# An embedding and CIN kernel: order of the first stores, of GpSimd's gathers and of the tile turns

## The diff under test

Pair 1 is stored on its own right after pair 0, and both are loaded before the rest of tile 0 is stored. POOL gathers all of tile 1 first, then makes pair 3's products, and only then begins with tile 2: 8 gathers in each of the steps of pairs 3 to 6, 9 from pair 7 on until all are made. The ids for a chunk of gathers are loaded in an order to match. ACT sorts a tile's rows at the beginning of the step in which it is turned, no longer in the step before. PE turns tile 1 in group 1 of step 5 (before: group 2), the other tiles in group 2 (before: group 1). Layer 1 stays in one piece, in group 2, up to step 7 (before: step 6). 8 of 28 warming matmuls ahead of layer 2 and the 12 in step 5 are gone.

```diff
--- before.py
+++ after.py
@@ -57,7 +57,6 @@
 PIECES = ([(FIELDS * b, TURN * b, FIELDS - TURN * b) for b in range(BLOCKS)]
           + [(FIELDS * (b + 1) - TURN * b, 0, TURN * b) for b in range(1, BLOCKS)] + [(P128, 0, SHIFT[-1])])
 STORES = len(PIECES)
-GATHER_LEAD = 2
 DVE_PAIRS = 3
 MT = FIELDS // 4
 GROUP = 4
@@ -68,11 +67,12 @@
 PICKED = 19
 
 
-WARM_START, WARM_PICKED, WARM_LAYER2, WARM_STEP5 = 16, 20, 28, 12
+WARM_START, WARM_PICKED, WARM_LAYER2 = 16, 20, 20
 
 TOWER1_IN_STEP = {PAIRS + 1: {3: 0}, PAIRS + 2: {1: 1}, PAIRS + 3: {3: 2}, PAIRS + 4: {1: 3}}
 HALF = BATCH // 2
 H1_PAIR = 27
+SECOND_DONE = 7
 
 
 def field_order(sizes):
@@ -211,7 +211,7 @@
         rows_spread = sem("rows_spread")
         rows_sorted = sem("rows_sorted")
         tile_turned = sem("tile_turned")
-        first_stored = sem("first_pair_stored")
+        first_stored = [sem(f"pair{t}_stored") for t in range(2)]
         lines_ready = sem("lines_ready")
         x0_turned = sem("x0_turned")
         rot0_spread = sem("rot0_spread")
@@ -356,9 +356,7 @@
                 if tile > 0 and tile < TILES and j == 0:
                     store_lines(tile)
                     wait_stored(tile)
-                if t == 1:
-                    wait_stored(0)
-                if 0 < t < PAIRS:
+                if 1 < t < PAIRS:
                     if t >= SLOTS:
                         load_x4(t)
                     load_xb(t, 0)
@@ -367,19 +365,29 @@
                     load_xb(t, 1)
                     if DVE_PAIRS <= t < SLOTS:
                         load_x4(t)
-
-                nxt = tile + 2
-                if nxt < TILES:
-                    sp.wait_ge(gathered[j], 16 * TPC * (nxt - 1))
-                    load_ids(nxt, j)
+                if t > 1:
+                    load_ids_ahead(t)
+
+            def load_ids_ahead(t):
+
+                chunk = t + 2 * PPT - 1
+                if chunk < PPT * TILES:
+                    sp.wait_ge(gathered[chunk % PPT], 16 * TPC * (chunk // PPT - 1))
+                    load_ids(chunk // PPT, chunk % PPT)
 
             sp.wait_ge(lines_ready, 1)
-            for piece in PIECES[0:STORES:2]:
-                store_piece(sp, 0, 0, 1, piece).then_inc(first_stored, 16)
-            sp.wait_ge(first_stored, 16 * STORES)
-            for part in range(2):
-                load_xb(0, part)
-            store_lines(0, 1)
+            for t in range(2):
+                for piece in PIECES[0:STORES:2]:
+                    store_piece(sp, 0, t, t + 1, piece).then_inc(first_stored[t], 16)
+            for t in range(2):
+                sp.wait_ge(first_stored[t], 16 * STORES)
+                load_xb(t, 0)
+                if t > 0:
+                    load_x4(t)
+                load_xb(t, 1)
+            store_lines(0, 2)
+            load_ids_ahead(1)
+            wait_stored(0)
             steps(step)
             sp.wait_ge(y_ready, 2)
             sp.dma_start(y_out, y_sb).then_inc(y_stored, 16)
@@ -388,13 +396,16 @@
 
         @block.gpsimd
         def _(pool):
-            def gather(tile, c):
-
-                pool.wait_ge(ids_loaded[c], 16 * tile)
-                wait(pool, rows_sorted, tile - 1)
-
-                pool.sem_inc(gather_let_go, 1)
-                for n in range(TPC * c, TPC * (c + 1)):
+            def gather(count, first):
+
+                for at in range(first, min(first + count, FIELDS * TILES)):
+                    tile, n = at // FIELDS, at % FIELDS
+                    c = n // TPC
+                    if n == 0:
+                        wait(pool, rows_sorted, tile - 1)
+                    if n % TPC == 0:
+                        pool.wait_ge(ids_loaded[c], 16 * tile)
+                        pool.sem_inc(gather_let_go, 1)
                     pool.indirect_dma_start(
                         out=rows[:, tile % 2, n, :], out_offset=None, in_=tables[n],
                         in_offset=bass.IndirectOffsetOnAxis(ap=ids_sb[:, n:n + 1], axis=0),
@@ -453,18 +464,17 @@
                     pool.tensor_tensor(z1[:, slot, 0:L1_FULL, :],
                                        x4[:, slot, :].unsqueeze(1).broadcast_to([P128, L1_FULL, COLS]),
                                        xb[:, s, 0:L1_FULL, :], ALU.mult).then_inc(z1_ready, 1)
-                ahead = PPT * (tile + 1) + j + GATHER_LEAD
-                if ahead < PPT * TILES:
-                    gather(ahead // PPT, ahead % PPT)
+                if t >= DVE_PAIRS:
+                    early, late = min(t, SECOND_DONE) - DVE_PAIRS, max(t - SECOND_DONE, 0)
+                    gather(TPC if t < SECOND_DONE else TPC + 1, 2 * FIELDS + TPC * early + (TPC + 1) * late)
                 for n in range(2):
                     lag = 4 + 2 * n
                     i, jj = tile + (j - lag) // PPT, (j - lag) % PPT
                     if not isinstance(i, int) or 0 <= i < TILES:
                         dim_sum(n, i, jj)
 
-            for c in range(GATHER_LEAD):
-                gather(1, c)
-            steps(step)
+            gather(FIELDS, FIELDS)
+            steps(step, first=1)
 
 
         @block.scalar
@@ -536,6 +546,7 @@
                 p = PPT * tile + j
                 t1, t2 = p - 2, p - 4
                 if turn_in(p):
+                    sort_rows(turn_in(p))
                     copy_lines(turn_in(p))
                 if in_range(t1):
                     relu(0, tile + (j - 2) // PPT, (j - 2) % PPT, l1_done, t1 + 1, acc1, True)
@@ -548,8 +559,6 @@
                     spread(1, t2, j, 1)
                 if in_range(p - 1):
                     squares(p - 1)
-                if turn_in(p + 1):
-                    sort_rows(turn_in(p + 1))
                 parts = tower1_parts(p)
                 for g in parts:
                     if g < GROUPS - 1:
@@ -570,9 +579,10 @@
             nc.scalar.activation(x4[:, 0, :], x0_ps, ACT.Copy).then_inc(x0_ready, 1)
             act.wait_ge(lines_ready, 1)
             for piece in PIECES[1:STORES:2]:
-                store_piece(act, 0, 0, 1, piece).then_inc(first_stored, 16)
-            act.wait_ge(x0_ready, 1)
+                store_piece(act, 0, 0, 1, piece).then_inc(first_stored[0], 16)
             squares(0)
+            for piece in PIECES[1:STORES:2]:
+                store_piece(act, 0, 1, 2, piece).then_inc(first_stored[1], 16)
 
             relu(0, 0, 0, l1_done, 1, acc1, True)
             spread(0, 0, 0, 0)
@@ -823,17 +833,15 @@
                 if in_range(p - 3) or in_range(p - 5):
                     wait(pe, r_ready[1], min(p - 4, PAIRS) if isinstance(p, int) else p - 4)
                     wait(pe, r_ready[2], p - 6)
-                if isinstance(p, int) and p == PPT + 1:
-                    keep_warm(WARM_STEP5, turned)
                 for g in range(GROUPS):
 
-                    if p < PPT + 3:
+                    if p < 2 * PPT:
 
                         if g == 2:
                             layer1(p - 2, j % 2)
                     elif g < GROUPS - 1 and in_range(p - 2):
                         layer1(p - 2, j % 2, range(2 * g, min(2 * g + 2, L1_TILES)))
-                    if turn_in(p) and g == (2 if p == PPT + 1 else 1):
+                    if turn_in(p) and g == (1 if p == PPT + 1 else 2):
                         turn(turn_in(p))
                     if in_range(p - 3) and in_range(p - 5):
                         both_layers(p, j % 2, g)
```

## What the kernel has to compute

```python
e = jnp.stack([tbl_n[ids[:, n]] for n in range(32)], axis=1)      # 1024 x 32 x 16
x0 = xk = e
for W in (W0, W1, W2):                                            # 32 x hk_1 x 64
    xk = jax.nn.relu(jnp.einsum('bmd,bhd,mhk->bkd', x0, xk, W))
    outs.append(jnp.sum(xk, axis=2))
h = jnp.concatenate([jnp.concatenate(outs, axis=1), dense_ctx], axis=1)
h = jnp.maximum(h @ W_top1 + b_top1, 0.0)
h = jnp.maximum(h @ W_top2 + b_top2, 0.0)
y = h @ W_top3
```

## Where the time went without the edit

| what | value |
|---|---|
| median time | 672.45 us |
| profiled execution: time, span | 675.45 us, 673.6 us |
| DVE busy | 588.0 us (87%) |
| PE busy | 610.6 us (91%) |
| POOL busy | 441.8 us (66%) |
| ACT busy | 330.3 us (49%) |
| DVE products, L668 | x256, 564.3 us busy, 41.5 us idle before them |
| PE, layers 2 and 3, L796 | x1920, 443.3 us busy, 24.9 us idle |
| POOL gathers, L398 | x224, 217.0 us busy, 63.5 us "issue" between them |
| POOL products, L453 | x29, 132.1 us busy, mean 4556 ns |
| mean granted TensorE clock | 0.975 of full speed |

### Its profile

One profiled execution on the slowest core, in us unless ns is written; L12 is line 12 of the kernel. 1 busy time (PEld: TensorE's weight loads), 2 busy tenths in 40 slices (PEclk: granted clock), 3 DMA queues, 4 the chain that ended last, 5 costly groups with the idle time before them and its releaser, 6 DMA issues.

```text
span 673.6 us, 8608 instructions
## 1 busy us (share of the span) xinstructions
PE 610.6 (91%) x3130; PEld 259.2 (38%) x3130; DVE 588.0 (87%) x289; ACT 330.3 (49%) x579; POOL 441.8 (66%) x354
## 2 busy tenths in 40 slices
PE   6849676899999999999999999999999999999998
PEld 6724322233333333333333333333333333333453
DVE  5548919399999999999999999999999999999920
ACT  0304432455555555555556555665555555554512
POOL 7777773888888888887888788877841624220210
PEclk9989969799999999999999999999999999999999
DMA  9597138434744554446443744356444533100000
GB/s 296 155 284 233 8 68 298 137 122 104 223 141 144 140 191 130 134 161 199 145 145 131 232 145 144 130 149 215 138 136 109 213 125 132 63 1 0 2 1 0
DMA packets 49069, 93.05 MB, mean 138 GB/s; under 512 B 12753, under 2 KB 35745, under 8 KB 40706
## 3 DMA queue, kind: packets, MB, share of 16 engines
q1 hardware_dynamic: 41074, 90.38, 40.7%
q0 software_dynamic: 7584, 1.96, 3.1%
q10 hardware_dynamic: 368, 0.16, 0.1%
HBM read 82.75 MB, written 9.70 MB: 137 GB/s over the span
## 4 chain that ended last, share of the span: by engine, by line
DVE 55%; PE 20%; issue 8%; POOL 5%; DVEq 0%; POOLq 0%
DVE z L668 55%; PE acc_l L796 12%; POOL rows L398 3%; POOL z L453 2%; PE acc_l L781 2%; PE acc_l L807 1%; PE xk L759 1%; PE turned L817 1%; PE turned L759 1%; PE acc_l L759 1%; PE acc_l L747 0%; PE acc_l L748 0%; PE turned L747 0%; PE xk L902 0%; PE turned L748 0%
## 5 line engine op out<-in xcount | busy, mean ns | idle before, releaser
L668 DVE TENSOR_TENSOR z<-xb,xk 128x2048 f32<-128x2048 f32 x256 | 564.3, 2277 | 41.5 <-PE acc_l L796 18.5
L796 PE MATMUL acc_l<-z,w_sb 128*64 128x512 f32 x1920 | 443.3, 603 | 24.9 <-DVE z L668 24.8
L398 POOL DMA_INDIRECT rows<-tbl,ids_sb x224 | 217.0, 969 | 64.9 <-issue 63.5
L796 PEld LDWEIGHTS acc_l<-z,w_sb 128*64 128x64 f32 x1920 | 149.0, 138 | 275.5 <-issue 275.3
L453 POOL TENSOR_TENSOR z<-x,xb 128x2048 f32<-128x2048 f32 x29 | 132.1, 4556 | 73.9 <-DMA xb<-wheel 60.9
L519 ACT ACTIVATE xk<-r 32x512 f32<-32x512 f32 x256 | 151.6, 592 | 15.3 <-DVE z L668 11.5
L501 ACT ACTIVATE r<-acc_l 64x256 f32<-64x256 f32 x72 | 27.3, 379 | 209.4 <-PE acc_l L781 191.9
L781 PE MATMUL acc_l<-z,w_sb 128*64 128x256 f32 (+1 forms) x640 | 93.4, 405 | 25.7 <-POOL z L453 16.2
L781 PEld LDWEIGHTS acc_l<-z,w_sb 128*64 128x64 f32 (+1 forms) x640 | 50.4, 142 | 90.4 <-issue 59.5
L515 ACT ACTIVATE xk<-r 64x512 f32<-64x512 f32 x128 | 76.2, 596 | 6.1 <-DVE z L668 3.6
L413 POOL TENSOR_TENSOR zacc<-zacc,r 128x512 f32<-128x512 f32 (+1 forms) x32 | 41.0, 1280 | 47.6 <-ACT r L505 32.5
(11 more groups left out here) (62 smaller groups left out, 132.4 us busy)
## 6 DMA issues: line engine op xcount, KB each, us to landing
xb<-wheel SPq DMA_DIRECT2D x64, 1024.0 KB, 5.1
x<-wheel SPq DMA_DIRECT2D x124, 64.0 KB, 2.0
rows<-tbl,ids_sb POOLq DMA_INDIRECT x237
wheel<-lines SPq DMA_DIRECT2D x14, 160.0 KB, 2.9
wheel<-lines SPq DMA_DIRECT2D x7, 256.0 KB, 2.3
wheel<-lines SPq DMA_DIRECT2D x7, 224.0 KB, 3.1
wheel<-lines SPq DMA_DIRECT2D x8, 192.0 KB, 3.4
xb<-pack SPq DMA_DIRECT2D x1, 1152.0 KB
```

The lines of the kernel that those rows point to most:

```text
L398: pool.indirect_dma_start(out=rows[:, tile % 2, n, :], out_offset=None, in_=tables[n], in_offset=bass.IndirectOffsetOnAxis(ap=ids_sb[:, n: ...
L668: nc.vector.tensor_tensor(z[:, n, g % 2, :, :], xb[:, s, v0:v0 + GROUP, :], xk[n][:, u, :].unsqueeze(1).broadcast_to([P128, GROUP, COLS]), ...
L796: last = nc.tensor.matmul(acc[bank][HID * n:HID * (n + 1), :], weights[n][:, k, :], z[:, n, g % 2, v, :], start=k == 0, stop=k == 2 * MT - 1)
```

## On the chip

New time over old: 0.9775, so faster.

The kernel after the change takes 657.62 us (656.83 to 658.91, 4 runs) where the kernel before takes 672.73 us in the same comparison: a ratio of 0.9775, 95% interval 0.9754 to 0.9795, or 15.1 us less. The profiled executions lie further apart than the medians: 675.45 us before, which is 2.7 us above its median, and 657.23 us after; their spans differ by 18.2 us.

The account below looks back on a forecast made before the run. From 139.75 us VectorE alone was taken to bound the kernel. Starting that stretch earlier gains 26.7 us and the ninth gather gives back 6: 672.45 - 26.7 + 6 = 651.7 us; predicted 651.5, range 644 to 660.

Parts of the forecast that it names:

- The ninth gather: POOL's step rises to 18.2 us, over VectorE's 17.6; some 6 us lost as short stalls between about 250 and 450 us.
- Pair 3's products ahead of tile 2's gathers: On POOL, pair 3's products start near 64 us instead of 84.19, ending VectorE's 14.99 us wait at 99.51.
- The early turn of tile 1: PE turns tile 1 at about 69 us instead of 93.4; pair 4's products start near 86 instead of 111.58.
- Pair 1 stored alone: Pair 1's load, for which VectorE waits 8.27 us at 46.70, should be there some 6.5 us sooner.
- The chain from pair 4's products to the restart of VectorE: Eight gathers and the sum that frees r keep 17.9 us; VectorE restarts near 104 instead of 129.45 us.
- The slower way that the prediction named: POOL falls behind, the whole 10.6 us and a second chain at six tiles are lost, PE runs slower: 678 us.
- the later turns: Turning the other tiles later on PE should hide behind groups that PE waits for anyway.
- the sum (651.7): Whole kernel: 672.45 - 26.7 + 6 = 651.7 us.
- the pause in front of the next products: VectorE's 1.42 us idle before 139.75 us goes, with pair 5's layer 1 moved to a later group.
- Less warming: The warming taken away lies in waits of PE and was given nothing.

## Review

### Why the prediction was right, and where its sizes were off

The kernel was forecast at 651.5 us and took 657.6, 15.1 us less than before. The main cause of the gain is the order on POOL and PE around tile 1. Before, POOL made pair 3's layer 1 products behind sixteen gathers for tile 2 (at 84.19 us), PE turned tile 1 only behind layer 1 of pair 3 (at 93.4 us), and pair 4, the first of tile 1, could be stored, loaded and multiplied only after that. The change takes both off the chain: the products start at 62.87 and the turn at 70.39 us. With both undone, and nothing else, the kernel took 672.35 us against 650.33 us with both in place, each with eight gathers per step: 22.0 us. The 672.35 us are the time of the kernel before (672.4 us). The ninth gather per step then gives 7.3 us back, which leaves 14.7 of the 15.1 us measured.

**Pair 3's products ahead of tile 2's gathers: right.** The prediction put them near 64 us; they start at 62.87. With sixteen gathers ahead again, but the early turn kept, the kernel took 660.19 us against 650.33, so this part carries 9.9 us. One link was told wrongly: the prediction let the turn of tile 1, near 69 us, follow from these products. In the new order the turn stands ahead of layer 1 of pair 3 and does not wait for POOL: with the products at 82.98 us it came at 68.86. What it waits for is group 0 of PE's step 5, which needs VectorE's products. POOL's late products cost time by another way, through layer 1 of pair 3, behind which VectorE stood idle for 17.21 us.

**The early turn of tile 1: right, and more bound up with the order on POOL than was said.** Put back behind layer 1 of pair 3, it cost 3.7 us where pair 3's products are made first (nine gathers per step), and 12.2 us where they come behind sixteen gathers (eight per step). In the first case PE waits only for its own group, a few us; in the second it stands for 12.24 us in front of layer 1, and the turn with it.

**Pair 1 stored alone: right in place, close in size.** The prediction had it 6.5 us sooner; its first products moved from 46.70 to 40.88 us, 5.8 us. Without the early store the kernel took 661.81 us against 657.62, 4.2 us more. The prediction did not say what those 6.5 us are worth. They count through PE's step 5: without the early store its group 0 began at 71.28 us instead of 65.11, and the turn came at 74.87 instead of 70.39. They count only since the turn no longer waits for POOL: the kernel with the two parts above undone has the early store, and is no faster than the one before.

**The chain from pair 4's products to the restart of VectorE: right.** 17.9 us were taken over from the trace before; 87.87 to 105.79 us is 17.9.

**The ninth gather: right in cause, and close in size.** The prediction had POOL at 18.2 us a step over VectorE's 17.6 and a loss of some 6 us between 250 and 450 us. (Its 0.6 x 18 is 10.8 us and not 10.6, which is 0.2 us in the sum.) POOL's products in the kernel after:

```profile
154.51 4.57 POOL L464 TENSOR_TENSOR z<-x,xb 128x2048 f32<-128x2048 f32 x1
...
227.57 4.56 POOL L464 TENSOR_TENSOR z<-x,xb 128x2048 f32<-128x2048 f32 x1
```

Four steps took 73.06 us, 18.27 each. PE then waits for POOL, as in this row, and VectorE for PE:

```profile
324.95 1.08 PE L791 MATMUL acc_l<-z,w_sb 128*64 128x256 f32 x8 [1.64 <-POOL z L464]
```

VectorE's stalls begin at 292 us, after PE's first wait for POOL at 288 us, and end at 439 us, as the steps with nine gathers do (the last is over at 445 us). With eight gathers per step VectorE had no stall there, its 212 products took 6.2 us less, and the kernel 7.3 us less (650.33 us). The slower way that the prediction named, the whole 10.6 us lost and a second chain through the later turns, did not come: the stalls sum to 5.6 us. The prediction does not show how its 678 us for that way are added up.

**Where the 5.9 us between the sum (651.7) and the measurement (657.6) lie.** First, the restart of VectorE came at 105.79 us and not near 104. Second, the pause in front of the next products, which the prediction let vanish, became two (1.11 and 0.48 us) in place of 1.42. The 33rd product of layers 2 and 3 starts at 125.14 us; before it would be at 139.75 + 4 x 2.203 = 148.56. So the start gained 23.4 us, not 26.7: 3.3 us of the error. Third, the next 212 products took 472.8 us, and 467.6 before (616.15 less 148.56): the ninth gather gave back 5.2 us against the kernel before, 0.8 less than the 6 in the sum. These make 2.5 us. The remaining 3.4 us lie between traced executions and medians: the traced spans differ by 18.2 us, the medians by 15.1, and the sum set out from 672.45 us where the median in the comparison was 672.73. Durations read from an execution of 675.45 us were taken off a median 3 us shorter. Part of the idle time read there is probably not in the typical execution: the kernel with both parts undone, traced at 672.5 us, has pair 3's, pair 4's products and the restart 1.0, 2.3 and 2.3 us sooner than the trace before.

**Less warming: given nothing, and this stays open.** In the trace after the change PE idles 2.95 us ahead of step 5 and takes 5.35 us for a group that takes 3.65 at the full clock; in four other kernels without the twelve warming matmuls it took 3.65 us behind the same idling. With the twelve put back the median was 2.3 us lower (655.31), with intervals that overlap slightly and no sign of it in the profiled execution.

Not tried alone: the eight warming matmuls less ahead of layer 2, layer 1 in one piece in step 7, and the later turns of tiles 2 to 7. With eight gathers VectorE has no break between 124.56 and 590.6 us, so the later turns cost nothing there. All these parts, the early store and the missing twelve are also in the kernel with both parts undone, which took the time of the kernel before: together they change nothing there, and whether one pays for another is not shown.

### What to carry to other kernels

An engine that serves two masters should do the work that the current step waits for first, and the work for later steps behind it: 16 gathers of 1.25 us ahead of one product cost 9.9 us by themselves and 22 us together with a turn queued behind that product. Before more background work is put into a step, compare the engine's own pace with that of the bottleneck: at 16.98 against 17.6 us a step there was room for eight gathers and half a ninth, and the ninth made the bottleneck wait for its helper from 292 to 439 us. And when several parts open one chain, try them together as well as alone: the early store was worth 4.2 us where the turn did not wait for POOL, and the kernel that has it, but whose turn waits, was no faster than before.

### What the runs showed of the hardware

A POOL product of 2048 elements in each partition took 4.56 us, where VectorE takes 2.28 us for the same size. It stayed between 4.50 and 4.59 us in every stretch, also where VectorE was busy all the time. The Trainium skill, in GPSIMD Engine Reference, "Elementwise — side-by-side cycle accounting", gives 4497 and 2293 ns for an f32 addition of this size; these traces agree (4557 and 2278 ns).

From 26 us on an indirect gather costs POOL 0.94 to 0.99 us and 0.30 us until the next, 1.25 us in all, also beside VectorE's products for layers 2 and 3. Two gathers of each execution, between 40 and 63 us, took 2.0 to 3.0 us instead. In all eight traces these two fall on VectorE's two layer 1 products, and end 0.8 us behind them. The product after the change stands above, at 40.88 us and over at 43.17; the gather is

```profile
41.59 2.41 POOL L409 DMA_INDIRECT rows<-tbl,ids_sb  x1 [0.30 <-issue]
```

and over at 44.00. By the kernel's text those products read both inputs from SBUF (the on-chip memory of the tiles), and the products for layers 2 and 3 read one of them from PSUM (the memory that PE writes); that this is the reason was not tried.

PE's granted clock fell after each long idle of PE, to 0.66 of full speed from 80 to 100 us in the kernel before, where PE had idled 9.23 us. After every idle of 4.35 to 14.2 us between 40 and 140 us the matmuls took longer than at full speed: 4.0 to 4.7 us for the 20 of layer 1 in place of 2.5, and 8.5 to 8.8 us for 32 of layers 2 and 3 in place of 7.1. After idles of 2.3 to 3.0 us it went both ways, in executions of nearly the same kernel. The granted clock was 1.00 from 40 to 60 and 0.91 from 60 to 80 us in the trace after the change, and 0.83 and 1.00 with eight gathers, neither with warming in step 5. The timeline of PE with the warming put back, read up to 115 us, shows both levels of the same matmul:

```profile
85.18 3.65 PE L806 MATMUL acc_l<-z,w_sb 128*64 128x512 f32 x16 [1.33 <-DVE z L678]
...
111.70 3.55 PE L806 MATMUL acc_l<-z,w_sb 128*64 128x512 f32 x8 [8.38 <-DVE z L678]
```

228 ns each in one row, and 444 ns each at the beginning of the other, after 8.38 us of idling. The Trainium skill, in TensorE: Matmul & The Clock Gate, "Wait — 56ns, not 53.3ns?", has 215.7 and 426.7 ns between starts at 512 columns for the clocks of 2.4 and 1.2 GHz; these rows agree within some 6%.
